# A decoder on eight cores: norms spread by two transposes, biases folded into products, zero-tile fillers, key/value folds moved two blocks ahead

## The chip, the cores and the metric

One Trainium2 chip. All 8 cores run the same program, each on one of the 8 sequences of the batch (128 tokens of 128 features); they exchange nothing. The metric is the device time in microseconds of the slowest core for one execution. Engines are named as in the profile: PE (TensorE matmul, with PEld for its weight loads), DVE (VectorE), ACT (ScalarE), POOL (GpSimd), SP (SyncE, which here only issues DMAs).

## The reference

Three stages in a row, each on a residual stream x; everything is float32.

```python
x = x + L0_attn(layernorm(x))              # 8 blocks
x = x + L0_xattn(layernorm(x), ctx, ctx)   # gated decay attention, 4 heads of 32
x = x + L0_ffn(layernorm(x))               # 6 layers of windowed attention and a gated MLP

# a block of L0_attn, n = 0..7, features 128
Q = elu(x@Wq + bq) + 1;  K = elu(x@Wk + bk) + 1;  value = x@Wv + bv
KV = sum_s K*value;  Ksum = sum_s K
V = Q * KV / (Q*Ksum + 1e-6)
x = ln(gelu(V@Wo + bo) + x) * ln1_s + ln1_b
x = ln(gelu(gelu(x@W1 + b1)@W2 + b2) + x) * ln2_s + ln2_b     # W1 is 128x512

# a layer of L0_ffn, i = 0..5, 16 heads of 64, window 32
x = local_attention(shift(x)@Wqkv, rotary, l2 norms, scales) @ Wo + x
x = (a * gelu(g)) @ W2 + b2 + x,  [a, g] = (ln(shift(x))*ln_g + ln_b) @ W1 + b1
```

## The kernel before

Activations lie feature-major (`xf`, `x1`: 128 features by 128 tokens) for the matmuls and token-major for the norms, so each norm turns its result by a PE transpose. Each engine runs its own list in the order in which it is written; semaphores join them. `ps[0]` to `ps[7]` are the eight PSUM banks. A float32 matmul is two passes of 128 columns on PE, a transpose is one; `N x4` in a timeline is therefore two matmuls.

**A norm** (`layer_norm`, L671 to L675; `norm_rstd`, L912; `turn_norm`, L238; `turned_norm`, L681). DVE: `bn_stats`, `bn_aggr` into `mv` (mean, variance). POOL: `ln_r = variance ** -0.5`. DVE: `xn = (src - mean) * ln_r`. PE: transpose of `xn` into `ps[5]`. DVE: times scale plus bias into `x1`, `xf` or `xnf`. It is one chain across four engines. There are 25: the input's, two in each of 8 blocks, `LN_CTX`, `LN_LOC`, one in each of 6 layers.

**A block n** (`attn_block`, once on each engine). PE: K and Q (L286, banks 0 and 1, on biases laid there ahead by `column_biases`, L252 and L253: a one-row product of the bias and an extra product of ones), V (L287), the residual by a transpose into `ps[4]` (L289), a row bias (L257), then `fold` or fillers. ACT: `ekq = exp` (L536). DVE and POOL make `ksum`, `kneg`, `kinv`, `kvsum`; POOL scales Wo into `wos` (L929); DVE takes `rden` (L701). PE: `wos` by ones (L294), `FILL_O` = 1 filler, `wos` by `rden` (L297), `fold` or fillers, the norm's transpose. ACT: gelu (L542). First norm, then W1 (L305, 8 passes, banks 6, 7, 0, 1), the residual's transpose (L307), ACT's four `hh` (L547), W2 (L310), gelu (L550), PE's `column_biases` of the next block, `fold` or fillers, second norm. In blocks 1 to 6 POOL makes two table products (`tabs`, L948) right after the second norm's `ln_r`.

**Fillers.** `keep_clock(n, bank)` (L244) issues n bf16 products of the identity with 512 columns into an unused bank; nobody reads them. The counts are `FILL_V0, FILL_V, FILL_O, FILL_LN = 2, 4, 1, 7` and so on.

**Folds.** `fold` (L275) multiplies pairs of Wv and Wo head by head for the layers of stage three, 16 half-height passes for each half layer, 12 halves in all; ACT copies each out of two banks (L530). They lie in blocks 4 to 7, three in a block (`FOLD_FROM` = 4), and wait for `wf` in DRAM order (`wf_in0` .. `wf_in5`, L214 and L219). In blocks 0 to 3 fillers stand at their places.

**DMA order** on SP, waiting for nothing up to the first two `wf` and `w3`: x, identity, Wk/Wq/Wv of block 0, `rows` (biases as rows), `par1`, the rest of block 0's weights, the other constants, `w1` of blocks 1 to 7 (768 KB each), `par3`, `qks`, four small ones, `wf[0]`, `wf[1]` (1 MB each), `w3[0]`, `w3[1]`.

**Stage two** (PE L332 to L373) has the chain LN_CTX, `q_feat` (ACT, L562), gates (L342), `lf` (DVE, L742), running sum (L354), decays, weights, `h2`, group norm, LN_LOC, with fillers in its waits; all folds must be out before it begins.

**A layer l** of stage three: PE queries and keys, values (banks 6, 7, 6, 1), turns, scores, turned weights, `weigh`; then the shift `xms`, its transpose into bank 1 (L490), the norm, W1 (L505), gated product, W2. `scores(l, t)` has `FILL_S` = 0, 0, 2, 2 fillers ahead of it; POOL forms inverse norms (L960, L970).

Of the kernel before, what the change touches and what calls it, by code (L numbers as in the profile page):

```python
# [33 lines left out]
P_BV, P_S1, P_B1, P_S2, P_B2, P_F1 = range(6)  # L34
# [31 lines left out]
X_BANK = 1  # L66
# [3 lines left out]
FOLD_FROM, FOLD_SLOTS, FOLD_BANKS = 4, 2, [(6, 7), (0, 2), (6, 7)]  # L70
FOLDS = 2 * LAYERS
# [6 lines left out]
R_GATE, R_B2, R_END = RB * BLOCKS, RB * BLOCKS + 8, RB * BLOCKS + 8 + D  # L78

# [4 lines left out]
def ln_block(n, k):  # L84
    return 1 + 2 * n + k
# [24 lines left out]
def program(nc, A):  # L110
    ctx = ExitStack()
    with ctx:
# [21 lines left out]
        ones_h = sb("ones_h", [1, 128], BF16)  # L134
        minus_one = sb("minus_one", [128, 1])
        minus_half = sb("minus_half", [128, 1])
        scratch = sb("scratch", [128, 1 + 2 * (1 + BLOCKS + LAYERS)])
        rows = sb("rows", [1, R_END])
        par1 = sb("par1", [128, BLOCKS, NP1])
# [8 lines left out]
        xn = sb("xn", [128, D])  # L148
# [24 lines left out]
        wvo = sb("wvo", [128, LAYERS, HEADS, D])  # L173
        xs, xa, xms, xmid, xnf = (sb(n, [128, S]) for n in ("xs", "xa", "xms", "xmid", "xnf"))
# [21 lines left out]
        def _(sp):  # L196
# [891 lines left out]
```

## Time and profile before

| | us |
|---|---|
| median of 3 runs (lowest, highest) | 311.08 (310.89, 332.57) |
| the profiled execution | 311.06 |
| its span on the slowest core, core 4 | 309.3 (all cores 308.0 to 309.3) |
| block 2, from its first K pass to that of block 3 | 12.61 |
| stage two, last gelu of the blocks to the first queries | 20.8 |
| a layer of stage three, queries to queries | 29.8 |

The span runs from a core's first instruction to its last. A timeline row gives start, duration, engine, line, operation, output and inputs, and how many rows were merged. A row of the chain gives only start, duration, engine and line: it is the path that ended last, followed back from the last instruction. Matmul rows include the time until the result is out, so back-to-back passes overlap in them.

### The profile page before, as it was taken

Reading aid. Unit: us, or ns where it says so; the run is one execution under the profiler, and the core shown is the slowest. Engines: PE = TensorE matmul, PEld = TensorE weight load, DVE = VectorE, ACT = ScalarE, POOL = GpSimd, SP = SyncE. Lnnn points to the kernel's source line nnn. Section 1 sums busy time; section 2 is a strip of 40 time slices with the busy share of each in tenths; the row PEclk is TensorE's granted clock in tenths of the full one; section 3 lists DMA queues with packets and bytes.
Section 4 is the critical chain, followed back from the end, with each engine's and each line's share of the span. In section 5 each row is a group of like instructions: output and inputs, shape, how many; then the busy total and the mean of one; then the engine's idle time right before and its main releaser. Section 6 shows DMA issues by size and latency. Waiting matters only on the chain.

```text
span 309.3 us, 4751 instructions; the slowest of 8 cores (308.0 to 309.3 us)
## 1 busy us (share of the span) xinstructions
PE 267.5 (86%) x1673; PEld 172.6 (56%) x1673; DVE 169.9 (55%) x491; ACT 179.7 (58%) x455; POOL 109.5 (35%) x181
## 2 busy tenths in 40 slices
PE   2998887989889888897999799979987998899886
PEld 1564553666657644344754575466456645754574
DVE  2424434334343335697369737873885388449743
ACT  1334533467666631269556946794588558756862
POOL 1212313223222110395029404920591069008800
PEclk9999999999999999899999999999999999999999
DMA  6999980031343000000022004100500050000000
GB/s 132 297 323 266 311 313 6 2 115 37 123 152 122 2 0 1 0 2 0 1 89 120 1 2 142 64 2 1 205 4 1 0 207 3 2 1 0 0 3 8
DMA packets 4634, 23.66 MB, mean 77 GB/s; under 512 B 897, under 2 KB 1793, under 8 KB 3073
## 3 DMA queue, kind: packets, MB, share of 16 engines
q1 hardware_dynamic: 4610, 23.36, 23.2%
q8 instruction: 13, 0.21, 0.3%
q14 instruction: 11, 0.09, 0.1%
HBM read 23.29 MB, written 0.07 MB: 76 GB/s over the span
## 4 chain that ended last, share of the span: by engine, by line
PE 42%; POOL 21%; ACT 15%; DVE 12%; issue 8%; DMA 1%; SPq 0%; POOLq 0%; DVEq 0%; ACTq 0%
PE ps L244 9%; PE ps L449 6%; POOL inv L960 6%; POOL wf L981 5%; PE ps L305 3%; ACT cc L612 3%; ACT dd L612 3%; PE ps L275 2%; PE ps L310 2%; PE ps L413 2%; POOL wf L985 2%; PE ps L238 2%; POOL ln_r L912 2%; ACT L654 2%; POOL inv L970 2%
## 5 line engine op out<-in xcount | busy, mean ns | idle before, releaser
L244 PE MATMUL ps<-ident_h 128*128 128x512 bf16 x240 | 69.1, 399 | 2.4 <-ACT cc L612 2.2
L912 POOL TENSOR_TENSOR ln_r<-mv,minus_half 128x1 f32<-128x1 f32 x25 | 13.7, 548 | 122.8 <-DVE mv L673 122.8
L960 POOL TENSOR_TENSOR inv<-ss,minus_half 128x4 f32<-128x4 f32 x42 | 42.1, 1019 | 1.0
L244 PEld LDWEIGHTS ps<-ident_h 128*128 128x128 bf16 x240 | 22.0, 103 | 22.4 <-issue 4.1
L449 PE MATMUL ps<-pt,w 128*128 128x128 f32 x192 | 25.1, 279 | 0.0
L404 PE MATMUL ps<-wvo,xs 128*128 128x512 f32 x48 | 23.6, 593 | 0.0
L449 PEld LDWEIGHTS ps<-pt,w 128*128 128x128 f32 x192 | 23.2, 191 | 0.2
L825 DVE TENSOR_TENSOR wf<-ps,tabs 128x512 f32<-128x512 f32 x36 | 23.0, 681 | 0.0
L705 DVE TENSOR_TENSOR yy<-act,ps 128x128 f32<-128x128 f32 x16 | 4.6, 287 | 30.6 <-ACT act L550 21.1
L394 PE MATMUL ps<-w,xs 128*128 128x512 f32 x36 | 19.6, 627 | 2.0 <-DVE wf L814 2.0
L847 DVE TENSOR_REDUCE mx<-ps 128x2 f32<-128x256 f32 x48 | 18.0, 418 | 4.9 <-PE ps L435 4.1
L547 ACT ACTIVATE hh<-ps,par 128x128 f32<-128x128 f32 x32 | 9.1, 368 | 19.5 <-PE ps L305 19.5
L622 ACT ACTIVATE pt<-ps 128x512 f32<-128x512 f32 x24 | 14.4, 601 | 7.6 <-PE ps L413 7.6
L603 ACT ACTIVATE qkt<-ps 128x512 f32<-128x512 f32 x24 | 14.6, 610 | 6.9 <-PE ps L413 6.9
L413 PE MATMUL ps<-cst,wf 128*128 128x128 f32 x96 | 15.1, 279 | 3.9 <-DVE wf L838 2.2
L238 PE MATMUL ps<-cst,xn 128*128 128x128 f32 x25 | 8.5, 338 | 11.1 <-DVE xn L675 6.5
L435 PE MATMUL ps<-qkt 64*128 64x128 f32 x192 | 17.2, 297 | 0.9
L590 ACT ACTIVATE w<-ps 128x512 f32<-128x512 f32 x18 | 10.7, 597 | 10.8 <-PE ps L394 10.8
L595 ACT ACTIVATE w<-ps 128x512 f32<-128x512 f32 x24 | 14.4, 598 | 4.4 <-PE ps L404 4.4
L413 PEld LDWEIGHTS ps<-cst,wf 128*128 128x128 f32 x96 | 10.5, 141 | 10.2 <-issue 7.6
L435 PEld LDWEIGHTS ps<-qkt 64*128 64x128 f32 x192 | 12.6, 186 | 6.4 <-issue 3.8
L238 PEld LDWEIGHTS ps<-cst,xn 128*128 128x128 f32 x25 | 3.6, 144 | 22.3 <-DVE xn L675 17.7
(193 smaller groups left out, 577.0 us busy)
## 6 DMA issues: line engine op xcount, KB each, us to landing
w<-in_w_dram SPq DMA_DIRECT2D x6, 1557.0 KB, 9.1
wf<-in_wf_dram SPq DMA_DIRECT2D x6, 1024.0 KB, 5.6
w<-in_w_dram SPq DMA_DIRECT2D x7, 768.0 KB, 14.7
w<-in_w_dram SPq DMA_DIRECT2D x1, 576.0 KB, 7.0
qks<-in_qk_scale_dram SPq DMA_DIRECT2D x1, 384.0 KB, 22.1
cst<-in_consts_dram SPq DMA_DIRECT2D x1, 320.0 KB, 7.4
w<-in_w_dram SPq DMA_DIRECT2D x1, 192.0 KB, 4.5
tok<-in_x_dram SPq DMA_DIRECT2D x1, 64.0 KB, 1.7
```

The source lines that it names most:

```text
L238: pe.transpose(ps[5][:, 0:S], xn[:, :], ident).then_inc(sem("xnt_ps"), 1)
L244: pe.matmul(ps[bank][:, :].rearrange("p (h t) -> p h t", h=4), ident_h[:, :], ident_h[:, :].unsqueeze(1).to_broadcast([128, 4, 128]), star ...
L394: pe.matmul(ps[(t + 1) % 2][:, :], xs[:, :], w3[l % SLOTS][:, W_QK + 512 * t:W_QK + 512 * t + 512], start=True, stop=True).then_inc(sem("q ...
L404: pe.matmul(ps[V_BANKS[t]][:, :], xs[:, :], wvo[:, l, 4 * t:4 * t + 4, :].rearrange("p h f -> p (h f)"), start=True, stop=True).then_inc(s ...
L413: t = pe.transpose(ps[2 + m % 2][:, 128 * c:128 * c + 128], part, ident)
L435: m = pe.matmul(ps[S_BANKS[t % 2][p]][:, S * j:S * j + S], qkt[t % 2][f, j, :], qkt[t % 2][f, 2 + j, :], start=False, stop=True, skip_grou ...
L449: m = pe.matmul(ps[0][:, 0:S], v3[:, 4 * t + i, :], pt3[t % 2][:, i, :], start=False, stop=(t == QUADS - 1 and i == 3))
L612: ins = act.activation(p3[t][:, h, :], ps[S_BANKS[t % 2][p]][:, S * j:S * j + S], ACT.Exp, bias=off3[t][:, p, j:j + 1], scale=inv3[t][:, h ...
L825: dve.tensor_tensor(dst[t][:, :, :].rearrange("p (c h) e -> p c h e", c=2), bank, tabs[:, l, i, :, :].unsqueeze(2).to_broadcast([128, 2, 4 ...
L847: st.mark(dve.tensor_reduce(mx3[t][:, p, :], scores, AX.X, ALU.max))
L912: pool.tensor_tensor(ln_r[:, :], mv[:, 1:2], minus_half[:, :], ALU.pow).then_inc(sem("ln_rstd"), 1)
L960: pool.tensor_tensor(inv3[t][:, h], ss3[t][:, h], minus_half[:, :].to_broadcast([128, 4]), ALU.pow)\
```

## The change

- **Norms.** DVE subtracts the mean alone (`centred`, `yc`), which needs only `bn_aggr`; PE transposes `yc` into `ps[5]` (`turned`) while POOL computes `ln_r`; PE then transposes `ln_r` broadcast along the free axis, which gives 1/std of each token on every partition (`spread`, its own bank). DVE multiplies by the scale (`scaled`, `ts`), then by the spread bank (`normed`). In layers the mean is spread too, and subtracted on the feature-major side.
- **Norm biases** are no longer added to x. They reach their readers otherwise: `residual` lays a one-row product `norm_rows` into `ps[4]` and adds `x` by a plain matmul with the identity (two passes, not one transpose); `row_product` and `row_sum` add bias times Wk/Wq to the next block's row; `column_products` and `column_sum` (DVE, `cols1`) bias times W1 and times the next Wv; `w1_columns` does it in layers (six one-column products, `cols3`), three of them behind a new wait for `v_sb` of the layer's last values.
- **Fillers** multiply a zero tile, 6 + 4 + 1 of them stand ahead of block 0. Counts fall: `FILL_O` goes, `FILL_LN` 7 becomes 2 and 1, `FILL_V` is 10, 4, 0, ...; stage two's are about halved, and 15 around the group norm go.
- **Folds** stand one in each of blocks 2 to 7 ahead of `wos`, one more behind L297 and one behind W2 of block 7, one in stage two's decay wait, three in its group norm.
- **DMA:** `norm_rows` (8 KB) and `w1[1]` go ahead of the constants.
- The second residual product goes behind W2 instead of between W1 and W2.

```diff
-FILL_V0, FILL_V, FILL_O, FILL_LN = 2, 4, 1, 7
-FILL_FOLD = 2
-FILL_S = [0, 0, 2, 2]
-FILL_BACK, FILL_CTX, FILL_QF, FILL_LF, FILL_DD, FILL_CT, FILL_GN = 3, 5, 1, 4, 9, 1, 5
-FILL_XMS, FILL_LN3, FILL_XNF, FILL_UU, FILL_XS = 2, 7, 1, 1, 2
+FILL_START, FILL_ROWS, FILL_W = 6, 4, 1
+FILL_V, FILL_LN1, FILL_LN2 = [10, 4, 0, 0, 0, 0, 0, 0], 2, 1
+FILL_S = [0, 0, 1, 1]
+FILL_CTX, FILL_QF, FILL_LF, FILL_DD, FILL_CT = 3, 1, 2, 4, 2
+FILL_XMS, FILL_LN3, FILL_XNF, FILL_UU, FILL_XS = 2, 2, 1, 1, 2
...
+            sp.dma_start(norm_rows, A["norm_rows"]).then_inc(sem("norm_rows_in"), 16)
+            sp.dma_start(w1[:, 1, :], A["w1"][1]).then_inc(sem("w1_in1"), 16)
             sp.dma_start(cst[:, 128:], A["consts"][:, 128:]).then_inc(sem("const_in"), 16)
-            for n in range(1, BLOCKS):
+            for n in range(2, BLOCKS):
...
+            def turned(ln):
+                pe.wait_ge(sem("yc_ready"), ln + 1)
+                pe.transpose(ps[5][:, 0:S], yc[:, :], ident).then_inc(sem("xnt_ps"), 1)
+            def spread(ln, bank):
+                pe.wait_ge(sem("ln_rstd"), ln + 1)
+                pe.transpose(ps[bank][:, 0:S], ln_r[:, 0:1].to_broadcast([128, 128]), ident).then_inc(sem("r_ps"), 1)
...
+            def row_product(n):
+                pe.wait_ge(sem(f"w1_in{n}"), 16)
+                pe.matmul(ps[5][0:1, C_ROW:C_ROW + 2 * D], par1[:, n - 1, P_B2:P_B2 + 1], w1[:, n, W_K:W_K + 2 * D],
+                          start=True, stop=True).then_inc(sem("row_ps"), 1)
...
+            def residual(src, at):
+                if at is not None:
+                    pe.matmul(ps[4][:, 0:D], ones_row[:, :], norm_rows[:, at:at + D], start=True, stop=False)
+                pe.matmul(ps[4][:, 0:D], src, ident, start=at is None, stop=True).then_inc(sem("res_ps"), 1)
...
-                pe.transpose(ps[4][:, 0:D], xf[:, :], ident).then_inc(sem("res_ps"), 1)
-                row_bias(ps[3][:, 0:D], R_BLOCK + RB * n)
-                fold(n, 0, FILL_V if n else FILL_V0)
+                residual(xf[:, :], NB * (n - 1) + D if n else None)
+                if n == 0:
+                    row_bias(ps[3][:, 0:D], R_BLOCK)
+                if FOLD_BLOCK <= n:
+                    fold(n - FOLD_BLOCK)
+                if 1 <= n < BLOCKS - 1:
+                    row_product(n + 1)
+                keep_clock(FILL_V[n], 6)
                 pe.wait_ge(sem("wos_ready"), n + 1)
                 pe.matmul(ps[3][:, 0:D], ones_col[:, 0:1].to_broadcast([128, S]), wos[:, :], start=False, stop=False)
-                keep_clock(FILL_O, 5)
                 pe.wait_ge(sem("rden_ready"), n + 1)
                 pe.matmul(ps[3][:, 0:D], rden[:, :], wos[:, :], start=False, stop=True).then_inc(sem("o_ps"), 1)
-                fold(n, 1, FILL_LN)
-                turn_norm(ln_block(n, 0))
+                if last:
+                    fold(F_LAST_O)
...
+                    column_products(n, 2, FC if last else FC + 1)
...
+                pe.wait_ge(sem("src_ready"), 2 * n + 1)
+                pe.matmul(ps[4][:, 0:D], ones_row[:, :], norm_rows[:, NB * n:NB * n + D], start=True, stop=False)
+                keep_clock(FILL_LN1, 3)
+                turned(ln_block(n, 0))
...
+                spread(ln_block(n, 0), 6 if last else 1)
...
+                m.then_inc(sem("f_ps"), 1)
+                pe.matmul(ps[4][:, 0:D], x1[:, :], ident, start=False, stop=True).then_inc(sem("res_ps"), 1)
+                if last:
+                    fold(F_LAST_F)
+                else:
+                    column_biases(n + 1)
+                    column_products(n + 1, 0, 2)
+                keep_clock(FILL_LN2, 5)
+                turned(ln_block(n, 1))
+                spread(ln_block(n, 1), 4)
...
                 turn_qk(l, 2)
+                pe.wait_ge(sem("v_sb"), QUADS * (l + 1))
+                w1_columns(l, 0)
                 scores(l, 2)
                 turn_qk(l, 3)
+                w1_columns(l, 3)
                 scores(l, 3)
...
+            def centred(ln, src):
+                dve.wait_ge(sem("ln_v_ready"), ln + 1)
+                dve.tensor_scalar(yc[:, :], src, mv[:, 0:1], None, ALU.subtract).then_inc(sem("yc_ready"), 1)
...
+            def normed(ln, bank, dst):
+                dve.wait_ge(sem("r_ps"), ln + 1)
+                st.settle()
+                return dve.tensor_tensor(dst, ts[:, :], ps[bank][:, 0:S], ALU.mult)
...
+                dve.wait_ge(sem("mean_ps"), l + 1)
+                st.mark(dve.tensor_tensor(ts[:, :], xms[:, :], ps[5][:, 0:S], ALU.subtract))
+                dve.wait_ge(sem("r_ps"), ln_layer(l) + 1)
+                st.settle()
+                dve.scalar_tensor_tensor(out=xnf[:, :], in0=ts[:, :], scalar=p[:, Q_G:Q_G + 1], in1=ps[6][:, 0:S],
+                                         op0=ALU.mult, op1=ALU.mult).then_inc(sem("xnf_ready"), 1)
```

## Rows read from the trace of the kernel before

**Rows 1.** The page: its first line.

```profile
span 309.3 us, 4751 instructions; the slowest of 8 cores (308.0 to 309.3 us)
```

**Rows 2.** The chain of block 2 on core 4: start us, us, engine and line.

```profile
34.97 0.47 PE ps L286 x2
...
38.05 0.49 PE ps L294 x2
...
38.75 0.23 PE ps L297 x2
...
39.97 0.21 DVE mv L673
40.17 0.07 issue
40.25 0.56 POOL ln_r L912
...
42.07 1.16 PE ps L305 x8
43.23 0.11 PE ps L307
...
47.58 0.35 PE ps L286
```

**Rows 3.** Timeline of block 2: the operations from which prices are taken.

```profile
36.12 0.23 DVE L691 TENSOR_SCALAR eluf<-ekq 128x128 f32<-128x128 f32 x1
...
37.30 0.95 DVE L701 RECIPROCAL rden<-den 128x128 f32<-128x128 f32 x1 [0.35 <-ACT den L539]
...
39.32 0.29 DVE L705 TENSOR_TENSOR yy<-act,ps 128x128 f32<-128x128 f32 x1 [1.07 <-ACT act L542]
...
41.23 0.33 PE L238 MATMUL ps<-cst,xn 128*128 128x128 f32 x1 [0.75 <-DVE xn L675]
...
46.13 0.47 DVE L675 TENSOR_SCALAR xn<-yy,mv,ln_r 128x128 f32<-128x128 f32 x1 [0.66 <-POOL ln_r L912]
```

**Rows 4.** One line of the source, L825, DVE from PSUM beside POOL: durations in ns, min/median/max.

```profile
L825 DVE TENSOR_TENSOR wf<-ps,tabs x36: 679/681/683, 132.3 to 285.6; 128x512 f32<-128x512 f32 x36
```

**Rows 5.** Timeline of the head, block 0 and the issue of the first folds' weights.

```profile
7.88 1.22 PE L286 MATMUL ps<-xf,w 128*128 128x128 f32 x4
...
13.05 3.19 PE L244 MATMUL ps<-ident_h 128*128 128x512 bf16 x7
...
17.70 4.59 SPq L214 DMA_DIRECT2D wf<-in_wf_dram  x2
```

**Rows 6.** DMA issues about 17.8 us: KB, us from issue to landing.

```profile
wf<-in_wf_dram SPq DMA_DIRECT2D x1, 1024.0 KB, 18.5
```

**Rows 7.** Timeline of block 4: a fold of half a layer.

```profile
61.55 1.16 PE L275 MATMUL ps<-wf 64*128 64x128 f32 x16
```

**Rows 8.** Timeline of stage two: LN_CTX to the gates, and the running sum.

```profile
111.97 0.20 DVE L673 BATCH_NORM_AGGREGATE mv<-stats 128x2 f32<-128x9 f32 x1
...
113.93 0.39 PE L342 MATMUL ps<-gates,q_feat 128*128 128x8 f32 x2 [0.15 <-ACT q_feat L562]
...
115.10 0.16 DVE L742 SCALAR_TENSOR_TENSOR lf<-gt,g_ln 128x4 f32<-128x4 f32 x1 [0.38 <-ACT g_ln L569]
...
115.77 0.28 PE L354 MATMUL ps<-lf,cst 128*128 128x4 f32 x2
```

**Rows 9.** Busy time by stretch: us, busy us (x) of PE, PEld, DVE, ACT, POOL, PEclk, DMA.

```profile
119.10:122.50 3.40, 2.37 (x15) 1.46 (x14) 1.60 (x12) 1.17 (x3) 0.00 (x0) 1.00 0.00 0
122.50:125.90 3.40, 3.40 (x10) 1.19 (x10) 2.27 (x14) 0.00 (x0) 1.02 (x1) 0.50 0.00 0
```

**Rows 10.** Timeline of one layer of stage three: values, scores, norm, W1.

```profile
158.31 0.35 DVE L898 TENSOR_SCALAR xa<-ps,par 128x128 f32<-128x128 f32 x1
...
158.37 0.67 PE L385 MATMUL ps<-w,xs 128*128 128x256 f32 x2
...
170.07 0.60 ACT L595 ACTIVATE w<-ps 128x512 f32<-128x512 f32 x1
...
171.21 0.72 PE L435 MATMUL ps<-qkt 64*128 64x128 f32 x8
...
182.82 0.20 DVE L673 BATCH_NORM_AGGREGATE mv<-stats 128x2 f32<-128x9 f32 x1
...
184.98 1.59 PE L505 MATMUL ps<-xnf,w 128*128 128x128 f32 x12
```

More of the change, by code:

```diff
@@ L371, in _ @@
             mm_.then_inc(sem("h2_ps"), 1)
-            keep_clock(FILL_GN, 6)
-            pe.wait_ge(sem("gn_v_ready"), 1)
-            keep_clock(FILL_GN, 6)
-            pe.wait_ge(sem("gn_rstd"), 1)
-            keep_clock(FILL_GN, 6)
-            turn_norm(LN_LOC)
+            fold(F_GROUP)
+            fold(F_GROUP + 1)
+            pe.wait_ge(sem("h2_taken"), 1)
+            fold(F_GROUP + 2)
+            turned(LN_LOC)
+            spread(LN_LOC, 0)
+            fetched(F_GROUP + 2)
             def queries_keys(l, t):
@@ L451, in weigh, with w1_columns @@
                 m.then_inc(sem("av_ps"), 1)
+            def w1_columns(l, first):
+                for c in range(first, first + 3):
+                    at = W_G3 + (DI if c >= 3 else 0) + 128 * (c % 3)
+                    pe.matmul(ps[X_BANK][:, C_COLS + c:C_COLS + c + 1], w3[l % SLOTS][:, at:at + 128], par3[:, l, Q_B:Q_B + 1],
+                              start=True, stop=True, skip_group_check=True).then_inc(sem("cols3_ps"), 1)
             def layer(l):
@@ L558, in _ @@
                 attn_block(n)
-            act.wait_ge(sem("xnt_ps"), LN_CTX + 1)
-            act.activation(q_feat[:, :], ps[5][:, 0:S], ACT.Copy).then_inc(sem("qf2_sb"), 1)
+            fetch_fold(F_LAST_F)
             act.wait_ge(sem("gate_ps"), 1)
@@ L723, in _ @@
             layer_norm(LN_IN, tok[:, :])
+            centred(LN_IN, tok[:, :])
             dve.wait_ge(sem("ident_in"), 16)
             dve.tensor_copy(ident_h[:, :], ident).then_inc(sem("consts_made"), 1)
-            dve.wait_ge(sem("xnt_ps"), LN_IN + 1)
-            dve.tensor_copy(xf[:, :], ps[5][:, 0:S]).then_inc(sem("xf_ready"), 1)
+            scaled(LN_IN)
+            normed(LN_IN, 4, xf[:, :]).then_inc(sem("xf_ready"), 1)
             dve.wait_ge(sem("par_in"), 16)
@@ L730, in _ @@
                 attn_block(n)
-            dve.wait_ge(sem("back_ps"), 1)
-            st.mark(dve.tensor_tensor(tok[:, :], ps[4][:, 0:D], tok[:, :], ALU.add))
-            st.settle()
+            dve.wait_ge(sem("res_ps"), 2 * BLOCKS + 1)
+            dve.tensor_tensor(tok[:, :], ps[4][:, 0:D], tok[:, :], ALU.add).then_inc(sem("src_ready"), 1)
+            dve.wait_ge(sem("src_ready"), 2 * BLOCKS + 1)
             layer_norm(LN_CTX, tok[:, :])
+            centred(LN_CTX, tok[:, :])
+            scaled(LN_CTX)
+            normed(LN_CTX, 4, q_feat[:, :]).then_inc(sem("qf2_sb"), 1)
             dve.wait_ge(sem("g_abs_sb"), 1)
@@ L794, in _ @@
             st.settle()
-            st.mark(dve.tensor_tensor(tok[:, :], tok[:, :], hc[:, :, :].rearrange("p h e -> p (h e)"), ALU.add))
-            st.settle()
-            layer_norm(LN_LOC, tok[:, :])
-            dve.wait_ge(sem("xnt_ps"), LN_LOC + 1)
-            dve.tensor_copy(xs[64:128, 1:S], ps[5][64:128, 0:S - 1]).then_inc(sem("xs_hi"), 1)
-            dve.wait_ge(sem("xs_lo"), 1)
-            dve.tensor_copy(xa[:, :], ps[5][:, 0:S]).then_inc(sem("xa_ready"), 1)
+            dve.tensor_tensor(tok[:, :], tok[:, :], hc[:, :, :].rearrange("p h e -> p (h e)"), ALU.add)\
+                .then_inc(sem("src_ready"), 1)
+            dve.wait_ge(sem("src_ready"), 2 * BLOCKS + 2)
+            layer_norm(LN_LOC, tok[:, :])
+            centred(LN_LOC, tok[:, :])
+            scaled(LN_LOC)
+            dve.wait_ge(sem("r_ps"), LN_LOC + 1)
+            st.settle()
+            dve.tensor_tensor(xs[64:128, 1:S], ts[64:128, 0:S - 1], ps[0][64:128, 0:S - 1], ALU.mult).then_inc(sem("xs_hi"), 1)
+            dve.tensor_tensor(xs[0:64, :], ts[0:64, :], ps[0][0:64, 0:S], ALU.mult).then_inc(sem("xs_lo"), 1)
+            normed(LN_LOC, 0, xa[:, :]).then_inc(sem("xa_ready"), 1)
             def rotate(l, t):
```

215 lines of the change are left out of this document (137 added, 78 removed).

## Prediction

> **What bounds the kernel now.** I read the page first: core 4 sets the end with a span of 309.3 us, and the execution took 311.06, so 1.76 lies around the span [rows 1]. The median of the runs, 311.08, is the same but for 0.02, so I sum against the profile and add 1.76. Then the chain: in a block it is a single latency path that crosses PE, ACT, DVE and POOL with nothing to hide behind, 12.61 us from 34.97 to 47.58 [rows 2]. PE looks busy, but most of that is fillers and folds in other engines' waits. So engine sums matter little here; each link of the path does, and each piece of PE work only where it comes to stand on the path. Then the timeline for prices [rows 3, 5, 7, 8, 10], the DMA landings [rows 6] and the granted clock [rows 9].
>
> **The norm in a block.** Before, from the end of `bn_aggr` (40.17) to the first W1 pass (42.07) is 1.90 [rows 2]. After, two paths meet. Data: wake 0.04, `centred`, wake 0.05, transpose 0.33, wake 0.03, `scaled`. Spread: 0.07 and 0.56 on POOL [rows 2], 0.04, a transpose 0.33 [rows 3]: 1.00. `centred` is one subtraction with one column operand. DVE from SBUF with none takes 0.23 [rows 3]; from PSUM with one, 0.35 [rows 10], and I take 0.29 between them. `scaled` is the 0.35 itself. Data is thus ready at 1.09, a little behind the spread. Then 0.04, `normed` 0.29 by the product from PSUM [rows 3], and 0.05 to PE: 1.47. Gain 0.43 per norm, with 0.31 and 0.55 as bounds (0.06 either way on each of the two uncertain operations). The PE work ahead of the transpose is one-row product, three one-column products and 2 fillers, about 1.3 us in a wait of 1.5 us from the end of L297 to `yc`: covered, by 0.2. DVE's `column_sum` (a 5-column operation, at most the 0.16 of a 4-column one [rows 8]) runs while PE transposes: hidden.
>
> **The second norm.** `xn` took 0.47 at 46.13, 0.12 more than elsewhere, while POOL made its tables [rows 3], and K started 0.14, not 0.04, behind `xf` [rows 2]. From `bn_aggr` it was 2.10. The new one has 1.47 + 0.10 = 1.57 if the tables don't slow the new DVE operations. They read PSUM, and L825, from PSUM too, takes 679 to 683 ns in 36 cases although POOL is at work beside many of them [rows 4]. Gain 0.54; if they are slowed by the same ratio, 0.32. PE's work there is ten passes at 0.11 and a filler of 0.22, 1.3 us, against the same 1.5 from W2's end to `yc`: covered, again by 0.2.
>
> **The rest of a block.** Without `FILL_O`, L297 starts when `rden` is there, 37.30 + 0.95 = 38.25, and ends 0.38 later, 38.67, where it ended at 38.98: 0.30 (at least 0.22, one filler). The residual's transpose between W1 and W2 is 0.11 on the path [rows 2], and goes. The new folds stand ahead of `wos`: six passes of K, Q, V and four of the residual at 0.11 make 1.1, the fold 1.1 [rows 7], `row_product` two passes of 256 columns, 0.43 at twice the 0.11 of a 128-column pass (L385, of the same size, took 0.67 with its result out [rows 10]): 2.6 of the 3.08 between 34.97 and 38.05 [rows 2]. Covered while the weights are there.
>
> **The head.** Block 0 ran at the lower level: its seven fillers took 3.19 us [rows 5], twice what warm ones take, although the clock record reads full. Fillers ahead of block 0 should lift this, about 0.5 us earlier and two blocks of 11.2 instead of 27.1. But `fold(0)` now stands in block 2, and PE is in order: it waits for `wf[0]`, issued at 17.70 and landing 18.5 later, at 36.2 [rows 5, 6], behind all the block weights, which no compute holds back. With a warm head PE is there at about 31. So it stands 5 us; then fold 1.1, `row_product` 0.43, wake 0.05: `wos` at 37.8 instead of 38.05 [rows 2]. Nearly all that the head wins is lost there; 0.2 stays. `w1[1]`, `norm_rows` and the cost of block 0's ten fillers are hidden by this same wait. What is late next is only block 2's own remainder.
>
> **Sum up to the last gelu of the blocks.** From `wos` of block 2 to W2 of block 7: six first norms, six `FILL_O`, six residuals, 6 x (0.43 + 0.30 + 0.11) = 5.0; five second norms, 5 x 0.54 = 2.7.
>
> **Stage two.** Block 7's second norm 0.41 (no tables there), LN_CTX 0.35: from 112.17 to 113.93 it was 1.76 [rows 8], and with a plain copy from PSUM and no ACT step it is 1.41; three more residual passes cost 0.07 net. `lf` is ready at 115.26 but L354 starts at 115.77 since four fillers are still running [rows 8]; with two it starts at 115.34: 0.43. LN_LOC 0.1, since two shifted halves and now a third product follow each other on DVE where ACT shared them. Folds in the decay and group-norm waits (1.1 and 3.3 us) replace 1.1 and 4.9 us of fillers. Sum 1.2.
>
> **A layer.** From `bn_aggr` (183.02) to W1 (184.98) it was 1.96 [rows 10]. Now the mean's spread, the subtraction and POOL's path overlap; the spread of 1/std is last at 1.00, then 0.03, a product with one column operand 0.35, 0.05: 1.44. Gain 0.51. Against it stands the wait for `v_sb`: ACT brings the last values out at 170.67, and only then may PE do `w1_columns`, six passes at 0.11, one filler and two mask passes, so `scores(l, 2)` starts at 171.8 instead of 171.21 [rows 10]. Queued behind it are `turn_qk(3)`, `w1_columns(l, 3)` and `scores(3)`, and DVE's maxima. The layer's chain goes through ACT's exponentials there and has slack; the last scores come 0.15 to 0.2 later by my count, and I charge 0.2 (0 to 0.5, the last if all of the 0.6 but one filler stays). Net 0.31, six times: 1.9.
>
> **Total.** 0.2 + 5.0 + 2.7 + 1.2 + 1.9 = 11.0. Span 298.3, time 300.1.
>
> **Two rules of the skill.** The trace shows `xn` slowed beside POOL's tables but L825 not [rows 3, 4]. The Trainium skill, "SBUF — State Buffer", section "Who interferes with whom", says that a VectorE instruction with at most one SBUF input outside the 2-port modes does not contend with GpSimd, and that a `tensor_scalar` in a 2-port mode and GpSimd block each other, the later one fully. By that rule the second norm's gain is the 0.54 above, but `centred` would block POOL's power: that is rival C. The trace also shows the clock fall to its lower level once, after a stretch in which PE was busy 2.37 of 3.40 us, part of it transposes [rows 9]. The Trainium skill, "TensorE: Matmul & The Clock Gate", Part 4, says that transposes do not count as PE-busy the same way; this change trades fillers for transposes. That is rival E.
>
> **Rivals.**
> B. The head's gain survives: `fold(0)` finds its weights, because they land far earlier or PE is late for another reason only briefly. Blocks 0 and 1 then take 22.4 from about 7.4, so block 2 starts near 29.9, not 34.97: 4.9 more, 295.2. Against it: a landing at 36.2 [rows 5, 6]. Chance 0.10.
> C. `centred` starts some 0.03 ahead of POOL's power and holds it for its length: the spread comes at 1.25 instead of 1.00, 0.16 behind the data, in the 14 norms from block 2 on (not in layers, where DVE has no `centred`): 2.2, time 302.3. For it: the slowed `xn` [rows 3]; against: that was 0.12, no full block. Chance 0.12.
> D. `w1_columns` costs the whole 0.5 a layer and more: 6 x 0.5 = 3.0 worse, 303.1. For it: POOL, ACT and PE alternate there with little room. Against: ACT's exponentials cover. Chance 0.06.
> E. The clock falls in blocks 2 to 7. One block's fillers go from 19 to 3. At the lower level a pass costs 0.11 more: L286's four took 1.22 in block 0 [rows 5]. Sixteen W1 and W2 passes +1.8; PE's 2.6 ahead of `wos` become 5.2 against 3.1 of cover, +2.1; ahead of the second transpose +1.1; eight other passes on the path +0.9: 5.9 on a block of 11.2. A fall of 3.4 us, like the one of the trace [rows 9], thus costs 1.2. Nine eat the whole gain (311); with blocks 2 to 7 low half of the time, 0.5 x 6 x 5.9 = 17.7, the time is 317.8. For it: that fall came with PE busy about 70% before it [rows 9]. Against: folds and bias passes are real work on PE in the same waits, and no fall stands in the blocks before. Up to one fall a block (305 to 310) has 0.10, more (slower) 0.06.
> A. The sum as it stands: 0.56.
>
> **Numbers.** Time 300.1. Range: the bounds of the norms (12 x 0.12 = 1.4), tables (1.1), layers and C and a fall or two reach up to 305; downward B at 295.2. 295.0 to 305.2 leaves out E, 0.16. This kernel's measurement tells about 2% (6.2 us) from no change, so faster is below 304.9: A, B, C, D, 0.84. Same: 0.10. Slower: 0.06.
>
> **What would show it.** Right: PE idle for some 4 to 5 us ahead of the first L275-like fold in block 2, its release by `wf`; blocks 3 to 6 at 11.2 us each; 1.4 to 1.5 from `bn_aggr` to W1; layers at 29.5. Wrong: PEclk under 1.00 or passes above 0.11 apart in the blocks (E); POOL's power starting after `yc` is out (C); no wait for `wf` (B); layers at 30 (D).

## The result: 8% slower, and the profile after

| | before | after |
|---|---|---|
| median, us (this time beside each other on one chip) | 311.2 | 338.44 (335.59 to 341.85) |
| ratio after to before, 95% interval | | 1.082 (1.079 to 1.085) |
| profiled execution, us | 311.06 | 337.83 |
| its span on the slowest core | 309.3 | 336.0, core 5 (323.7 to 336.0) |
| mean granted clock of the cores | 0.99 to 1.00 | 0.87 to 0.92 |
| a block, K pass to K pass | 12.61 | 11.91 at full clock, about 17 at the lower level |
| last gelu's sum to the first queries (stage two) | 20.51 | 19.97 |
| a layer | 29.8 | 29.8 to 30.1 (core 5) |

Forecast were 300.1 us and a range of 295.0 to 305.2. In some executions two or more cores show a mean clock of 0.8 to 0.9 (5 of 52 of the kernel before, 25 of 51 of the versions from a_wide on, with five of a_order's eight and none of a_order4's four); the ratios leave such executions out, the medians don't. The first thing to read is the page's third line of slices, the clock. The page of the changed kernel, its parts 1, 2 and 4:

```profile
span 336.0 us, 5038 instructions; the slowest of 8 cores (323.7 to 336.0 us)
...
PE 304.9 (91%) x1776; PEld 214.4 (64%) x1776; DVE 175.8 (52%) x534; ACT 181.9 (54%) x453; POOL 110.3 (33%) x181
...
PE   6999999999999999896889988997998889799886
...
PEclk9695757575677777999999999999999999999999
...
PE 56%; POOL 17%; DVE 9%; ACT 8%; issue 7%; DMA 1%; SPq 0%; POOLq 0%; DVEq 0%; ACTq 0%
```

From about 25 to 134 us, slices 4 to 16 of 8.4 us each, PE is granted half to three quarters of its full speed. That is nearly all of stage one. Behind it the clock is full, and stages two and three take about what they took before. The windows of the slowest core say how busy PE was meanwhile (columns as in [rows 9]):

```profile
40.00:50.00 10.00, 9.76 (x46) 7.05 (x46) 4.04 (x15) 3.66 (x7) 2.21 (x6) 0.56 0.50 178
...
60.00:70.00 10.00, 10.00 (x47) 7.62 (x44) 2.79 (x9) 3.64 (x8) 1.00 (x2) 0.50 0.30 106
...
130.00:140.00 10.00, 9.10 (x64) 6.70 (x64) 3.69 (x14) 4.56 (x10) 1.10 (x2) 1.00 0.36 129
```

Busy for 10.00 of 10.00 us and at 1.2 GHz; later busy for 9.10 and at 2.4 GHz. In the kernel before, a stretch of the same blocks on the same core reads:

```profile
50.00:70.00 20.00, 17.73 (x136) 12.57 (x134) 7.50 (x25) 10.32 (x22) 4.36 (x10) 1.00 0.15 54
```

PE was less busy there and had its full clock. So the busy share in the profile doesn't tell which level is granted, and a slow PE makes that share larger. What the lower level does to a block is in the chain of block 3 (core 5, 17.0 us from K to K):

```profile
57.33 0.68 PE ps L336 x4
...
59.56 2.01 PE ps L322 x16
61.57 0.94 PE ps L286 x2
...
67.57 2.04 PE ps L374 x8
...
74.35 0.35 PE ps L336
```

The fold (L322) takes 2.01 us where it took about 1.1, W1 (L374) 2.04 where it took 1.16 [rows 2, 7]. PE's list ahead of `wos` no longer fits under DVE, ACT and POOL, and nearly the whole block has become one PE chain. Of the 40 blocks 2 to 6 on the eight cores five ran at full clock throughout, with a period of 11.91 us each; the others took 13.4 to 17.2.

The balance of the 26.7 us between the two spans, slowest core against slowest core: block 2 starts at 40.29, not 34.97 [rows 2], 5.3 lost; blocks 2 to 6 take 81.9, not 63.2, 18.7 lost; from block 7's K pass to the first queries it is 32.7 against 30.2, 2.5 lost; the layers make the rest, 0.2.

### The profile page after: what moved, and what is told of

Its sections match the earlier page's. It is cut to its first block, busy times and chain, and to the rows that moved or that the text cites. A ratio compares the mean times of both kernels' runs of the same rounds, so it can differ in the third digit from the quotient of the medians.

```text
span 336.0 us, 5038 instructions; the slowest of 8 cores (323.7 to 336.0 us)
## 1 busy us (share of the span) xinstructions
PE 304.9 (91%) x1776; PEld 214.4 (64%) x1776; DVE 175.8 (52%) x534; ACT 181.9 (54%) x453; POOL 110.3 (33%) x181
## 4 chain that ended last, share of the span: by engine, by line
PE 56%; POOL 17%; DVE 9%; ACT 8%; issue 7%; DMA 1%; SPq 0%; POOLq 0%; DVEq 0%; ACTq 0%
PE ps L266 6%; PE ps L531 6%; POOL inv L1107 5%; POOL wf L1128 5%; PE ps L322 5%; PE ps L374 4%; PE ps L378 4%; PE ps L495 3%; PE ps L298 3%; ACT dd L708 3%; POOL wf L1132 2%; PE ps L540 2%; PE ps L517 2%; ACT L751 2%; POOL inv L1117 2%
## 5 line engine op out<-in xcount | busy, mean ns | idle before, releaser
L1059 POOL TENSOR_TENSOR ln_r<-mv,minus_half 128x1 f32<-128x1 f32 x25 | 14.5, 580 | 155.1 <-DVE mv L770 155.1
L266 PE MATMUL ps<-zeros_h 128*128 128x512 bf16 x119 | 42.4, 435 | 1.0 <-DVE zeros_h L842 1.0
L643 ACT ACTIVATE hh<-ps,cols 128x128 f32<-128x128 f32 x32 | 11.0, 368 | 25.8 <-PE ps L374 25.2
L322 PE MATMUL ps<-wf 64*128 64x128 f32 x192 | 19.8, 372 | 0.0
L699 ACT ACTIVATE qkt<-ps 128x512 f32<-128x512 f32 x24 | 14.4, 599 | 9.1 <-PE ps L495 9.1
L266 PEld LDWEIGHTS ps<-zeros_h 128*128 128x128 bf16 x119 | 13.7, 124 | 8.7 <-issue 6.1
L322 PEld LDWEIGHTS ps<-wf 64*128 64x128 f32 x192 | 17.2, 268 | 2.2 <-issue 2.0
L718 ACT ACTIVATE pt<-ps 128x512 f32<-128x512 f32 x24 | 14.4, 601 | 7.5 <-PE ps L495 7.5
L517 PE MATMUL ps<-qkt 64*128 64x128 f32 x192 | 17.2, 297 | 0.0
L691 ACT ACTIVATE w<-ps 128x512 f32<-128x512 f32 x24 | 14.4, 598 | 4.4 <-PE ps L486 4.4
L629 ACT ACTIVATE ekq<-ps,minus_one 128x128 f32<-128x128 f32 x16 | 5.2, 365 | 19.6 <-PE ps L336 19.5
```

What stands on the lines that cost most here:

```text
L322: m = pe.matmul(ps[FOLD_BANKS[u][p]][:, D * j:D * j + D], wf[l % FOLD_SLOTS][f, F_V + at:F_V + at + D], wf[l % FOLD_SLOTS][f, F_O + at:F_O ...
L517: m = pe.matmul(ps[S_BANKS[t % 2][p]][:, S * j:S * j + S], qkt[t % 2][f, j, :], qkt[t % 2][f, 2 + j, :], start=False, stop=True, skip_grou ...
L1059: pool.tensor_tensor(ln_r[:, :], mv[:, 1:2], minus_half[:, :], ALU.pow).then_inc(sem("ln_rstd"), 1)
```

## Where a block stands when the clock is full

Core 3 had its full clock throughout block 2, which shows what the edits do by themselves. Its chain:

```profile
38.00 0.68 PE ps L336 x4
...
38.91 0.41 PE ps L305 x2
39.32 0.42 PE ps L306 x2
39.74 1.09 PE ps L322 x16
40.83 0.52 PE ps L286 x2
41.36 0.42 PE ps L348 x2
...
43.00 0.21 DVE mv L770
43.20 0.07 issue
43.28 0.65 POOL ln_r L1059
...
44.30 0.41 PE ps L310 x2
44.71 0.11 issue
44.82 1.13 PE ps L374 x8
45.95 1.11 PE ps L378 x8
47.06 0.22 PE ps L381 x2
...
47.92 0.54 PE ps L298 x4
48.46 0.24 PE ps L266
...
49.91 0.35 PE ps L336
```

11.91 us, against 12.61 before: the edits gain 0.70 a block, half of the 1.38 forecast. The one-row product (L305), the residual's (L306) and the row bias (L310) take 0.41 to 0.42 for their two passes each, not 0.22. The trace of the kernel before has this price. Its timeline of block 2 shows the row bias start at 35.92 and the next instruction at 36.33:

```profile
35.92 0.48 PE L257 MATMUL ps<-rows,ones_row 1*128 1x128 f32 x2
36.33 1.04 PE L244 MATMUL ps<-ident_h 128*128 128x512 bf16 x4
```

## The experiments

**Is it what the fillers multiply?** First the changed kernel with the identity back in all its fillers but the ten at the start, and the kernel before with a zero tile in its own.

```diff
# a_ident: after, keep_clock
-    pe.matmul(ps[bank]..., zeros_h[:, :], zeros_h...)
+    pe.matmul(ps[bank]..., ident_h[:, :], ident_h...)
# b_zero: before, keep_clock: ident_h -> zeros_h
```

> The changed kernel, but its fillers multiply the identity again (the zero tile only in the ten at the very start, where the identity has not landed). Theory 1, too little PE work in the waits of the norms, whatever its data: no change, 335 to 342 us, granted clock 0.87 to 0.92 on all cores. Theory 2, a zero tile counts less than the identity for the clock: the clock comes back to about 1.0 and the time falls to 300 to 306 us. Theory 3, the new kinds of work (one-row, one-column and half-height products, transposes) count less: no change either.

> The kernel before, with the zero tile in all its 240 fillers, counts as they were. Theories 1 and 3: 311 us and a granted clock of 0.99 to 1.00. Theory 2: the clock falls in the blocks, to below 0.95, and the time passes 318 us.

Measured: a_ident 340.35 us, clock 0.88 to 0.92, as slow as with zeros. b_zero 311.47, ratio 1.001 (0.9996 to 1.002), clock 0.99 to 1.00. A zero tile holds the clock as well as the identity does; the data is out.

**Is it their number?** The kernel before with fewer, and the changed kernel with more.

```diff
# b_few: before
-FILL_V0, FILL_V, FILL_O, FILL_LN = 2, 4, 1, 7
+FILL_V0, FILL_V, FILL_O, FILL_LN = 2, 4, 0, 2
# a_fill: after
-FILL_V, FILL_LN1, FILL_LN2 = [10, 4, 0, ...], 2, 1
+FILL_V, FILL_LN1, FILL_LN2 = [10, 4, 0, ...], 5, 4
```

> The kernel before with the identity fillers cut as in the change: FILL_LN 7 becomes 2, FILL_O 1 becomes 0 (FILL_V and the two behind each fold stay). Old norms, no new products. Theory 1: the clock falls in blocks 1 to 3, where fillers carried the waits, and less in blocks 4 to 7, where folds stand in them; mean clock 0.93 to 0.98, time 314 to 325 us. Theories 2 and 3: the clock stays at 1.0, and the time is that of before or up to 2.4 us (FILL_O, 8 x 0.3) below it, 308.5 to 311.

> The changed kernel with FILL_LN1 5 for 2 and FILL_LN2 4 for 1, zero tile as it is: six fillers (1.3 us at full clock) more in a block, so nine in each. Theory 1: the clock mostly holds (0.97 to 1.00); the fillers overrun their waits, which had 0.2 us to spare, by 0.45 us each, 16 x 0.45 = 7 us, on the 304 to 307 us that the change would take at full clock by its undisturbed blocks of 11.9 us: 311 to 316 us. Theory 2: they hardly help, above 330 us. Theory 3: they help in part, 318 to 330 us.

Measured: b_few 320.17 us, ratio 1.028 (1.024 to 1.033). Its windows on core 0:

```profile
50.00:70.00 20.00, 15.22 (x71) 10.15 (x70) 8.36 (x29) 8.40 (x16) 6.40 (x15) 0.73 0.01 1
...
90.00:110.00 20.00, 17.94 (x156) 13.07 (x154) 8.83 (x29) 13.55 (x26) 6.28 (x15) 1.00 0.31 107
```

The clock falls in blocks 0 to 3, where only fillers stood, and comes back in the course of block 4, which still took 15.0 us. Behind it, where three folds and six fillers stand in a block, blocks 5 and 6 took 12.49 us at full clock on every core. So fillers hold the clock where nothing else stands in the waits, and folds with six fillers hold it too; whether the folds would do it alone isn't shown.

a_fill brought the clock back to 0.97 to 1.00, but its undisturbed block takes 12.95 us (core 0), longer than the old 12.61: five and four fillers of 0.24 now stand on the path ahead of the two `turned`. The profiled execution took 322.11 us (the other 331.55), above the 311 to 316 expected with the clock back: only core 0 had no fall and spans 310.9, the others 312.1 to 320.3. Buying the clock back this way costs more than the norms gave.

**Do the transposes fail to count?** The two transposes of a block's norm as plain two-pass products with the identity.

```diff
# a_mm: after, turned and spread
-pe.transpose(ps[5][:, 0:S], yc[:, :], ident)
+pe.matmul(ps[5][:, 0:S], yc[:, :], ident, start=True, stop=True)
```

> The changed kernel with both transposes of every norm (of yc and of the broadcast ln_r) as plain matmuls with the identity, two passes each instead of one; all else, fillers too, as in the change. Theory 1 (the amount of PE work counts, b_few has shown it without any of the new work): two passes of 0.11 us more per norm are 0.4 us in 12 of block time, hardly a filler's worth (a_fill added six fillers, 1.3 us, a block); clock 0.88 to 0.92, 335 to 343 us. Theory 3 in its form that transposes do not count for the clock: clock above 0.95, time 315 to 325 us.

Measured: 337.4 and 344.67 us, no faster than the changed kernel. But the clock did move: the mean over the eight cores is 0.935 and 0.936, against 0.885 to 0.905 in the four executions of the changed kernel, and of the 40 blocks 2 to 6 fifteen ran at full clock, not five. Each of those took 12.23 us, 0.3 more than with transposes, and low ones up to 19.5. The cores spread:

```profile
core 2: 335.6 us, clock 0.898
core 3: 312.9 us, clock 0.989
```

One core held its clock nearly throughout and another didn't, with the same instructions. The edit changes the form of the transposes and doubles their passes, so it doesn't show which of the two helped. Either way it is at most a part: the clock stayed below the 0.95 that theory 3 asked for, and nothing of the time came back.

**Are a few fillers enough, and what do the layers' columns cost?** Filler counts between those tried, and `w1_columns` moved behind the first turn of the weights, where PE has time.

```diff
# a_mix1: after with FILL_LN1, FILL_LN2 = 4, 2; a_mix2: 3, 3; both:
-                pe.wait_ge(sem("v_sb"), QUADS * (l + 1))
-                w1_columns(l, 0)
                 scores(l, 2)
                 turn_qk(l, 3)
-                w1_columns(l, 3)
...
                 turn_p(l, 0)
+                pe.wait_ge(sem("v_sb"), QUADS * (l + 1))
+                w1_columns(l, 0)
+                w1_columns(l, 3)
                 turn_p(l, 1)
```

> The changed kernel with FILL_LN1 4 and FILL_LN2 2 (three fillers more in a block, six in all) and w1_columns of both halves moved behind turn_p(l, 0), where PE lay idle 1.2 us in the kernel before. Clock, theory 1: between the change (3 fillers, 0.87 to 0.92) and a_fill (9 fillers, 0.97 to 1.00), about 0.94 to 0.98. Blocks that stay at full clock: 11.9 + 2 x 0.22 + 0.1 = about 12.3 us. Layers: if the wait for v_sb and the products ahead of the scores ate the norms' gain (0.51 us a layer), a layer now takes 29.3 to 29.4 us instead of 29.8 to 30.0 (1.28 us of products in a gap of 1.2); if the gain was lost elsewhere it stays at 29.8. Time 312 to 322 us.

> As a_mix1, but FILL_LN1 3 and FILL_LN2 3: the same six fillers a block, one moved from the first norm's wait to the second's. In the undisturbed block of the change PE had 0.35 us of idle time ahead of the first norm's transpose and none ahead of the second, so a block at full clock should take 11.9 + 0.43 = 12.3 us again. If the place of the fillers matters for the clock, the two differ by more than 0.01 in it; if only their number does, they don't. Time 312 to 322 us.

Measured: 339.24 us (330.23 to 359.06) and 326.88 (318.98 to 336.08), clock 0.90 to 0.97 in the profiled executions. Both miss the 312 to 322 expected. A block at full clock takes the 12.3 us expected, but how often the clock falls stays inconclusive, as the executions scatter more than the two differ. On layers they are clear: a period of 29.1 to 29.4 against 29.8 to 30.1 in the changed kernel.

**Are the one-column products what doesn't hold the clock?** A block has five of them (L298, L300 in kernels with added lines), two passes each; they occupy PE and write a single column. In a_wide each is 128 columns wide, the bias column broadcast, with the same weights loaded and the same column read afterwards. Fillers are as few as in the changed kernel.

```diff
# a_wide: after
-pe.matmul(ps[2][:, C_COLS + c:C_COLS + c + 1], w, b, ...)
+pe.matmul(ps[2][:, C_COLS + c:C_COLS + c + 128], w, b.to_broadcast([128, 128]), ...)
# a_wide_late: a_wide with w1_columns moved as above
# a_wide_late32: a_wide_late with FILL_LN1, FILL_LN2 = 3, 2
```

> The changed kernel; only the one-column products of the blocks (column_products: bias times W1 and times the next Wv, ten passes a block) now move the bias column 128 times instead of once, into 128 columns, of which the first is read as before. The passes stand 0.11 us apart either way (a weight load sets that), so PE's time and the length of an undisturbed block, 11.9 us, stay; fillers stay at three a block. Theory 3, now in the form that a product of one column occupies PE but streams next to nothing, and so counts little for the clock: ten passes stream what five fillers would, the clock holds as in a_fill (0.97 to 1.00) or better, and the time is 304 to 316 us. Theory 1 in its narrow form, that only the missing fillers matter: 0.87 to 0.92 and 335 to 343 us.

> a_wide with w1_columns moved behind turn_p(l, 0) as in a_mix1. A layer took 29.24 us there against 29.8, so this is a_wide less 6 x 0.6 = 3.6 us: 300 to 312 us if a_wide's clock holds; 3 to 4 us below a_wide whatever the clock.

> a_wide_late with FILL_LN1 3 and FILL_LN2 2, five fillers a block instead of three. At full clock a block takes about 12.1 us (one filler finds idle time ahead of the first norm's transpose, the other overruns by 0.22), 8 x 0.2 = 1.7 us more than a_wide_late. Theory 3: if a_wide_late still shows falls, this shows fewer and less spread between cores; 301 to 310 us.

Measured: in the profiled execution of a_wide blocks 3 to 6 take 11.91 us on every core and no fall stands in them (block 2 does on six cores, and takes 14.4 and 16.5 on the two others, whose fold waited 0.85 and 1.96 us for its weights). Core 5:

```profile
50.00:70.00 20.00, 19.35 (x126) 14.17 (x124) 9.54 (x35) 10.86 (x23) 4.97 (x11) 1.00 0.15 54
```

The ratio to the kernel before falls from 1.082 to 1.0035 (1.0001 to 1.007), and to 0.991 (0.987 to 0.994) with the columns of the layers late. The wide products cost nothing: the full-clock block is 11.91 us with either. a_wide_late32 (308.59 to 321.81 us) has full clock in blocks 3 to 6 too, and they take 12.17: once the products are wide, more fillers only lengthen the path. The one edit of a_wide takes back 24.4 of the 25.5 us that the change had cost by its ratio. So products of one column occupy PE, but in the place of fillers they don't hold its clock. They aren't the cause by themselves: b_few loses the clock without any, and a_fill has most of it back with them as they are. The change took sixteen fillers out of a block and put into their waits too little that holds the clock, and either fillers or wide products mend that; the wide ones do it without lengthening the block.

**The layers' part by itself.** The blocks of before, with the new norm in layers and late columns.

> The kernel before with blocks and their fillers untouched, but the layers' norm of the change (mean and 1/std spread, cols3) with w1_columns behind turn_p(l, 0), FILL_LN3 2, and FILL_LF 2 in stage two. If the layers' part is worth 0.6 us each and FILL_LF 0.4 us, the time is 311.3 - 3.6 - 0.4 = 307.3 us with a clock of 0.99 to 1.00 (306.5 to 308.5). If the layers need the blocks' change or the clock falls in them with fewer fillers: 310 us or more.

Measured: 309.5 us, ratio 0.993 (0.991 to 0.996), clock 1.00 on all cores, four executions within 1.7 us. That is above the 306.5 to 308.5 expected: a layer takes 29.35 us, 0.5 less than before and not 0.6.

**The forecast's other steps, with the clock standing.** All from a_wide_late.

```diff
# a_two: stage two's waits
-FILL_CTX, FILL_QF, FILL_LF, FILL_DD, FILL_CT = 3, 1, 2, 4, 2
+FILL_CTX, FILL_QF, FILL_LF, FILL_DD, FILL_CT = 5, 2, 2, 5, 4
             fold(F_GROUP + 2)
+            keep_clock(4, 5)
             turned(LN_LOC)
# a_head: block 0's fillers and the order of the DMAs
-FILL_V ... = [10, 4, 0, 0,
+FILL_V ... = [4, 4, 0, 0,
             for n in range(2, BLOCKS):
+                if n == 4:
+                    sp.dma_start(wf[0]...)   # was behind gn_scale
                 sp.dma_start(w1[:, n, :] ...)
# a_both: both. a_order: a_two, wf[0] and qks ahead of w1[4], 10 fillers.
# a_order4: a_order with FILL_V = [4, 4, 0, ...
```

> The changed kernel with the wide bias products and the late w1_columns of the run before (313.88 us; profiled spans 301.5 to 305.6, clock 0.98 to 1.0, with the remaining low stretches between 109 and 132 us, in stage two), and 11 more zero-tile fillers in the waits of stage two: FILL_CTX 3 to 5, FILL_QF 1 to 2, FILL_DD 4 to 5, FILL_CT 2 to 4, and four ahead of the transpose of LN_LOC. Theory (the thinned-out waits of stage two let the clock fall there too): no or nearly no time at 0.50 between 105 and 135 us, spans 1.5 to 3 us shorter than without, so 300 to 303. Rival (it falls because of what the three folds of the group-norm wait are, products of half height, whatever stands around them): low stretches stay between 119 and 128 us and the spans stay at 301.5 to 305.6 or grow by the fillers' own 1 us.

> The same kernel (wide bias products, late w1_columns, stage two as it was) with the head changed: 4 instead of 10 fillers in block 0, and wf[0] issued ahead of w1[4] instead of behind w1[7]. The forecast's step was that the head's gain is lost because the fold of block 2 waits until 36.2 us for wf[0]; in the kernel as changed block 2 came only at 32.5 to 40 us and only some cores waited (2.23 us on core 2). Forecast's theory (the landing bounds the head): wf[0] lands near 27, no fold waits, block 0 is 1.9 us shorter (wos was ready at 11.5 and stood behind fillers until 14.7), block 2 starts near 31 on every core and spans fall by 2 to 4 us, to 298 to 301. Rival (the clock bounds the head: with fewer fillers ahead it falls in blocks 0 to 2): low stretches between 12 and 35 us, block 2 no earlier than 33 and spans unchanged or longer.

> Both edits together: stage two's 11 more fillers and the changed head. If both theories hold, the spans are 296 to 300 us, clock at 1.00 throughout, and the median 298 to 302 us, less than the 309.5 of the kernel before with the new layer norms. If the repeated executions still fall to the lower level where the profiled one does not, the median stays above 303 and the executions scatter by more than 5 us, as all versions with the new blocks did so far (307.35 to 319.7).

a_two, with ten fillers more (its expectation counts eleven): ratio 0.983 (0.980 to 0.986). The low stretches of stage two are gone: on core 4

```profile
105.00:115.00 10.00, 9.46 (x70) 6.57 (x71) 4.03 (x15) 4.29 (x11) 1.10 (x2) 1.00 0.29 108
115.00:125.00 10.00, 9.42 (x96) 7.21 (x96) 5.25 (x30) 3.93 (x9) 0.97 (x1) 1.00 0.01 2
```

where core 0 without these fillers had 0.77 and 0.89 (with them it has 1.00 in both). Three cores still waited in block 2 for `wf[0]`, 0.22 to 2.31 us, and there the timeline of core 4 shows what a wait of PE costs:

```profile
34.84 0.68 PE L336 MATMUL ps<-xf,w 128*128 128x128 f32 x4 [0.23 <-DVE xf L789]
...
38.88 1.57 PE L322 MATMUL ps<-wf 64*128 64x128 f32 x16 [2.31 <-DMA wf<-in_wf_dram]
40.39 1.01 PE L286 MATMUL ps<-w,par 128*1 128x256 f32 x2
```

2.31 us of waiting, and then the fold and L286 run at the lower level, 1.57 and 1.01 us where they take 1.16 and 0.59. The block took 15.68 us (its K pass at 34.84, the next at 50.52), 3.8 more than 11.91. On core 1, 1.68 us of waiting made it 15.1.

a_head (305.35 to 318.85 us) removed that wait on every core, and block 2 began at 31.8 to 34.6 us. Its profiled spans were 300.4 to 303.6, not the 298 to 301 expected; on five cores stage two kept its low stretches. The landing of `wf[0]` was in the way, as forecast, but a_both then showed the next one in line. The waits of core 4 between 20 and 60 us:

```profile
POOL tabs L1098 <- DMA qks<-in_qk_scale_dram: 3.4, 1, 3.4
```

POOL makes its tables at the end of block 1 and needs `qks`, which now sat behind the megabyte of `wf[0]`. Block 2's `wos` came late, PE stood, and the clock fell: block 2 took 16.2 us there, 18.0 on core 7. A wait doesn't always cost the clock. Core 0 of the same execution waited nearly as long as core 4 with its 1.79 us:

```profile
37.01 0.49 PE L350 MATMUL ps<-wos,ones_col 128*128 128x128 f32 x2 [1.64 <-POOL wos L1079]
```

Its block 2 took 13.61 us, 1.70 more than 11.91, which is the wait alone. The executions of a_both scattered, 304.85 to 315.91 us, ratio 0.987 (0.982 to 0.991).

> a_two with wf[0] and the table qks issued ahead of w1[4] and nothing else changed (the head keeps its 10 fillers). In a_both, POOL's table product at the end of block 1 waited up to 4.0 us for qks, which had been pushed behind wf[0]; block 2's wos came late, PE stood 2.37 us, and the block took 18.0 us with the clock low. Theory (the wait only moved from wf to qks, and each wait of 2 us at this place costs about as much again through the clock): with both early no wait for wf or qks stands in block 2, its period is 11.9 us on every core, every core's span is 301 to 302.5 (a_two: 301.4 to 302.5 where nothing waited, 305.4 where 2.31 us were waited), and the median is 303 to 305. Rival (block 2's low stretches come whatever the landings are, since DMA traffic of the head ends there): some cores keep a block 2 of 15 us or more and a span above 304.

> The same with 4 fillers in block 0 instead of 10. Theory (the forecast's head, with no landing in its way): block 0 is 1.9 us shorter, block 2 starts near 31 to 34 us, spans 299 to 300.5, so the forecast's 300.1 is reached but for 1 to 2 us, clock 1.00. Rival (the fillers of block 0 are needed to hold the clock in the head): low stretches between 5 and 17 us, as a_head had in three cores, and no gain over a_order.

With both ahead of `w1[4]` no wait for `wf` or `qks` stands on any core, and all sixteen profiled block 2s take 11.9 us. a_order has the ratio 0.981 (0.979 to 0.984), with a median of 316.94 us, a_order4 0.977 (0.976 to 0.978) with a median of 304.06 us, four executions between 304.00 and 304.22: in these four it beats both kernels. Its cores:

```profile
core 1: 302.3 us, clock 0.994
core 2: 298.4 us, clock 1.000
core 3: 300.6 us, clock 1.000
```

## Why the prediction was wrong, step by step

**The step that failed** is rival E's chance: a fall of the clock in blocks 2 to 7 was given 0.16, a slower kernel 0.06, since "folds and bias passes are real work on PE in the same waits". Bias passes aren't work that holds the clock where they are one column wide (a_wide against the changed kernel); and the folds were taken from blocks 4 to 7, where three stood in each, and spread as one a block, which no run tested apart. The trace of before had only one fall, [rows 9], and the absence of others was read as safety, though up to 19 fillers a block were standing in exactly these waits. b_few shows that this absence was their doing.

**The length of a low block came out right, by two misses.** 5.9 us on 11.2 was 17.1; core 5's block 3 took 17.0. But the block at full clock takes 11.91, so the lower level costs 5.1, not 5.9, and the forecast was too low by 0.7 in the one and too high by 0.8 in the other. With blocks 2 to 7 all low, 6 x 5.9 = 35.4 on 300.1 makes 335.5. That it lies near the 338.4 is luck in part: the blocks were not low throughout (81.9 us for five on core 5, where five of 17.1 are 85.5), and 5.3 us were lost ahead of block 2, which the sum leaves out. The case was worked out up to low half of the time and then weighed too lightly. The rule weighed with it, that transposes don't count as PE-busy in the same way (the Trainium skill, "TensorE: Matmul & The Clock Gate", Part 4), isn't what decided the time here: with plain products in their place the clock rose from about 0.90 to 0.935, but the time stayed as it was (a_mm).

**A block at full clock:** 0.70 gained, 1.38 forecast.
- First norm 0.28, not 0.43 (1.62 from `bn_aggr` to W1). The row bias L310 came to stand between the spread and W1, 0.41, and POOL's power took 0.65 instead of 0.56.
- Second norm 0.46, not 0.54. There PE's own list is last: from W2's end at 47.06 to the transpose at 48.70 it is 1.64, not the 1.3 forecast as covered.
- `FILL_O` 0.28, as forecast (0.30). Residual: nothing instead of 0.11, as W1 and W2 took 2.24 together where they took 2.20 with it.
- The work ahead of `wos` was priced at 2.6 and covered by 3.08; it is 3.36 (38.00 to 41.36) and sticks out by 0.28. L305 and L306, two passes each, take 0.83 together and not 0.44, and the six passes of K, Q and V 0.91, not 0.66.
- The term that was mis-sized is the 0.11 a pass, taken from runs of products. A two-pass product by itself takes 0.41 to 0.52, the four passes of L280 take 0.64 and the four of L298 0.54. That makes most of these misses; POOL's power and the residual are apart from it.

**The head.** The forecast had PE standing for 5 us for `wf[0]` in block 2. In the changed kernel PE came there too late to wait, on all eight cores: block 2 began at 32.7 to 40.6 us. On core 5 ten fillers of 0.4 us each stood ahead of `wos`, ready at 11.5 and multiplied from 14.4, and the granted clock, at 0.50 there from about 8 to 14 us, fell again at about 25. The timeline of block 0, core 5:

```profile
10.57 3.99 PE L266 MATMUL ps<-zeros_h 128*128 128x512 bf16 x10
14.40 0.39 PE L348 MATMUL ps<-wos,ones_col 128*128 128x128 f32 x2
```

So "the cost of block 0's ten fillers is hidden" missed. Rival B was right in that the landing can be moved and the gain then stays, but by less than its 4.9: in a_order4 block 2 starts at 33.9 in the median of the cores, 34.6 before. Only core 2, whose fillers took 0.26 us each in block 0 and not some 0.4, shows what a warm head would give: it starts block 2 at 31.8, and its span is 298.4.

**Stage two** gained 0.54 (20.51 on core 4 before, 19.97 on core 5 after), 1.2 was forecast with block 7's second norm in it. Block 7, with two folds more, got longer at full clock: from its K pass to the sum behind the last gelu it takes 10.13 us (a_order4, core 5) where it took 9.72; the forecast had counted its first norm, `FILL_O` and residual as gains. Single terms were not taken apart.

**The layers.** The norm's 0.51 is there: 1.44 forecast from `bn_aggr` to W1, and 1.44 measured, from 180.28 to 181.72 on core 5. But it is given back, and this is rival D as it was described: the first three columns stand on the chain, behind ACT's last values, and the other three behind them.

```profile
166.90 0.50 ACT w L691
...
167.44 0.83 PE ps L540 x6
...
169.96 0.56 PE ps L540 x6
...
180.28 0.07 issue
...
181.72 0.38 PE ps L601
```

Moved behind the first turn, they cost nothing: the period is 29.2, 0.6 less than before. The 0.2 charged was 0.7 (29.89 a layer with them there, core 5, and 29.20 in a_order4, core 0, against 29.83 before).

**Rival C** is there in size 0.09: `ln_r` beside `centred` took 0.65, alone 0.55 (second norm). The full block that it spoke of, 0.25, doesn't show.

**The sum with the clock standing.** a_order4's median is 304.06, not 300.1. Slowest core against slowest core (core 1, 302.3 us, and core 4 before) it gains 7.0 of the 11.0 forecast. The head gives 0.9 and not 0.2; blocks 2 to 6 3.7 and not 6.9; block 7 is 0.4 longer, where 0.8 was to be gained; stage two gives 0.5 and not 1.2; the layers, with their columns late, 2.3 and not 1.9. These five make the 7.0. The layers would give 3.9, but one of core 1's takes 31.0 us where the other cores' take 29.4, with the clock at 0.83 between 200 and 210 us.

## What to carry to other kernels

Fillers are a resource that the trace shows only when they are gone: before trading them for other PE work, list what would stand in each wait, and don't take it that the work holds the clock because it keeps PE busy. Here products of one column didn't, and the same products 128 wide did, at no cost in the block's length; that was worth 24 us. A wait of PE can cost more than its length, as the work behind it may run at the lower level: waits of 0.85 to 2.4 us in block 2 made it 2.5 to 6.1 us longer, though in a_both 1.14 and 1.64 made it 1.2 and 1.7 longer. So a DMA moved forward must be checked against every transfer that it pushes back, on every queue that waits for one.

## What was not expected of the hardware

- In blocks at the lower level PE reads as 98 to 100% busy, at full clock as 89% in the kernel before and 97% in a_wide: the profile's busy share doesn't tell which level is granted.
- Four passes of one-column products (L298) take 0.54 us on the chain and of 128 columns 0.64, with the block at 11.91 either way; the clock was 0.87 to 0.92 with the one and 0.98 to 0.99 with the other.
- A zero tile holds the clock as well as the identity does (311.47 us against 311.42).
- In block 0 the granted clock can read 1.00 while products take well over their later time. On core 4 of the changed kernel its ten fillers take 3.54 us, 0.35 each, at 1.00 from 11 to 15 us; on cores 0 and 2 they take 2.33, 0.23 each. On core 5, where they take 3.99, the record does show 0.50. The eleven fillers ahead of block 0 were thus enough on few cores.
- The same program holds its clock on one core (0.989) and not on another (0.898) of the same execution: near the edge the outcome isn't a property of the code alone.
